# A conditional stencil with attention pooling on one core: neighbours read from the loaded tile, the rest added in PSUM, x1 turned by every fourth column

**Trace summary.** One profiled execution on the slowest core, in us unless ns is written; L12 is line 12 of the kernel. 1 busy time (PEld: TensorE's weight loads), 2 busy tenths in 40 slices (PEclk: granted clock), 3 DMA queues, 4 the chain that ended last, 5 costly groups with the idle time before them and its releaser, 6 DMA issues.

```text
span 129.3 us, 1783 instructions
## 1 busy us (share of the span) xinstructions
PE 116.4 (90%) x460; PEld 69.2 (54%) x460; DVE 94.4 (73%) x156; ACT 84.0 (65%) x133; POOL 74.8 (58%) x86
## 2 busy tenths in 40 slices
PE   6799899399899999999909999999999999999960
PEld 5747764292457255755606455754765575466410
DVE  5769919710697699689996499769959997339770
ACT  1669966975599698769706098769887645136330
POOL 5526989999179959936991029955994610001000
PEclk9999999955999999999985699999999999999998
DMA  2999895580449977986059566964041404504564
GB/s 84 268 320 376 313 323 182 169 316 4 162 143 265 289 242 231 319 262 200 1 168 321 174 226 198 338 235 152 8 132 57 141 18 142 167 3 155 164 205 156
DMA packets 13860, 24.66 MB, mean 191 GB/s; under 512 B 1490, under 2 KB 2004, under 8 KB 13848
## 3 DMA queue, kind: packets, MB, share of 16 engines
q1 hardware_dynamic: 13836, 24.52, 58.3%
q10 hardware_dynamic: 12, 0.00, 0.0%
HBM read 16.13 MB, written 8.39 MB: 190 GB/s over the span
## 4 chain that ended last, share of the span: by engine, by line
PE 61%; DVE 12%; issue 8%; POOL 6%; ACT 4%; DMA 3%; SPq 2%; ACTq 0%; DVEq 0%; POOLq 0%
PE U L976 15%; PE hps L929 14%; PE xps L911 11%; PE tps L919 10%; PE sps L945 4%; DMA xin<-in_x 3%; POOL lr L498 3%; DVE X L662 2%; ACT xs L336 2%; POOL sq L514 2%; DVE outs L741 2%; ACT sq L343 2%; PE xps L976 1%; DVE tri L622 1%; DVE tfrow L673 1%
## 5 line engine op out<-in xcount | busy, mean ns | idle before, releaser
L498 POOL TENSOR_TENSOR lr<-xs 128x1020 f32<-128x1020 f32 (+1 forms) x16 | 29.4, 1837 | 0.0
L929 PE MATMUL hps<-x1T,W1s 128*128 128x512 f32 x64 | 29.3, 600 | 0.0
L976 PE MATMUL U<-X,M 128*128 128x512 f32 x60 | 29.0, 605 | 0.0
L662 DVE TENSOR_TENSOR X<-xps,lr 128x1024 f32<-128x1024 f32 (+1 forms) x9 | 10.5, 1165 | 19.1 <-PE xps L911 19.0
L366 ACT ACTIVATE x1T<-tps 128x512 f32<-128x512 f32 x33 | 18.1, 592 | 8.3 <-PE tps L919 7.6
L911 PE MATMUL xps<-xin,tri 128*128 128x512 f32 x38 | 22.5, 721 | 0.0
L741 DVE SCALAR_TENSOR_TENSOR outs<-U,fac,X 128x512 f32<-128x512 f32 x30 | 21.9, 731 | 0.7 <-ACT X L413 0.6
L919 PE MATMUL tps<-ident,X 128*128 128x128 f32 x132 | 19.3, 293 | 3.4 <-DVE X L654 3.2
L714 DVE COPY X<-U 1x512 f32<-1x512 f32 x28 | 18.8, 671 | 4.6 <-PE U L976 4.6
L505 POOL TENSOR_TENSOR lr<-lr,sq 128x1024 f32<-128x1024 f32 (+1 forms) x9 | 20.2, 2248 | 2.2 <-ACT sq L350 1.0
L919 PEld LDWEIGHTS tps<-ident,X 128*128 128x128 f32 x132 | 16.6, 154 | 7.9 <-issue 4.2
(11 more groups left out here) (106 smaller groups left out, 122.1 us busy)
## 6 DMA issues: line engine op xcount, KB each, us to landing
out<-outs SPq DMA_DIRECT2D x32, 252.0 KB
xin<-in_x SPq DMA_DIRECT2D x30, 256.0 KB, 3.3
ab<-in_x SPq DMA_DIRECT2D x28, 256.0 KB, 4.3
xin<-in_x SPq DMA_DIRECT2D x2, 252.0 KB
W1s<-in_L_cond_W SPq DMA_DIRECT2D x1, 256.0 KB, 4.7
xin<-in_x SPq DMA_DIRECT2D x2, 66.0 KB
out<-outs SPq DMA_DIRECT2D x2, 64.0 KB
xin<-in_x SPq DMA_DIRECT2D x6, 2.0 KB
```

Of the source, the lines that this page charges most:

```text
L498: pool.tensor_tensor(to[:, :, 1:D - 1], src[:, :, 0:D - 2], src[:, :, 2:D], ALU.add).then_inc(s_lr, 1)
L929: last = mm(hps[:, :], W1s[:, c, :], x1T[:, k % 2, c, :], start=(c == 0), stop=(c == DC - 1))
L976: mm(bank(j), weights, X1[:, i, :], start=True, stop=True).then_inc(s_U, 1)
```

**Starting point.**

| | us |
|---|---|
| three runs: lowest, median, highest | 129.27, 132.22, 132.41 |
| the profiled execution: its time | 131.05 |
| its span, first to last instruction | 129.3 |
| mean granted clock of TensorE in it | 0.943 |
| PE busy | 116.4 (90% of the span) |
| DVE busy, ACT busy, POOL busy | 94.4, 84.0, 74.8 |

**Computes.**

```python
lap_x = (left - 2.0 * y + right)          # neighbours along the 512 columns, reflected
lap_y = (above - 2.0 * y + below)         # neighbours along the 2048 rows, reflected
x1 = y + zX * lap_x + zY * lap_y + zR * y * (1.0 - y)      # one zX, zY, zR per batch
scores = jnp.tanh(x1 @ W1 + b1) @ v       # W1 is 512 x 128
p = softmax(where(mask, scores, -1e30))   # mask by the token type: prefix, postfix or all but one
out = x1 + (p @ x1) / count               # count of the allowed positions
```

**Change tried.** The parts of stage one are divided anew, and the opening is written in another order.

- POOL adds left and right from `xin` itself; `xs`, `x_scaled`, `square_scaled` and `add_square` are gone. ACT only squares (`squared`). DVE's `evict` now has two steps for an even pair: square times -zR plus the PSUM tile, back into PSUM, and `lr` times zX plus PSUM into `X1`. For an odd pair the third step takes the factor zX as well.
- Pairs 1 and 3 have `U` as their home in PSUM instead of `xps`. The sums over v and the token row move from `U` to `sps`; therefore `scores(0)` waits for `s_fast`.
- The three `tridiagonal` steps stand at the start, with `U` for what lies between; `first_pair` is gone, and pairs 0 to 3 go through `evict` ahead of the loop, the last of them ahead of `decision`.
- `carry` goes from DVE to ACT in every turn; `output` waits for it. The small copies of v, b1 and the tokens go to ACT.
- In a turn DVE now takes `evict` of the even pair between the two `middle` steps and the odd pair of the next group at the end; PE's `stencil` stands ahead of `scores`. `w1_product(0)` is cut into two halves, six warming matmuls stand at the very start, and two later groups of five are gone.
- `turn` takes every fourth column, `c:D:DC`, and `W1s` is loaded as whole rows of four W1 rows for each partition.

```diff
-                    sp.wait_ge(s_xs, q + 1)
+                    sp.wait_ge(s_lr, q + 1)
...
             load(0)
             load(1)
-            sp.dma_start(W1s[:, :, :], W1.rearrange("(c p) a -> p c a", p=P)).then_inc(s_w, 16)
-            for p in range(2, 2 * XS - 1):
+            load(2)
+            sp.dma_start(W1s[:, :, :], W1.rearrange("(p c) a -> p c a", c=DC)).then_inc(s_w, 16)
+            for p in range(3, 2 * XS - 1):
...
+            def squared(p):
...
+                if p >= 3:
+                    act.wait_ge(s_ev, p - 2)
+                nc.scalar.activation(sq[:, p % 3, 0:w, :], xin[:, p % XS, 0:w, :], ACT.Square).then_inc(s_sq, 1)
...
+                if k >= 1:
+                    carry(j)
+                    carry(j + 1)
+                if 2 * k + 6 < PAIRS:
+                    squared(2 * k + 6)
                 exp(k)
...
+                if 2 * k + 5 in ASIDE:
+                    factor_of_x(2 * k + 5)
+                if k >= 1:
+                    carry(j + 2)
+                    carry(j + 3)
                 weights(k)
...
-                src, to = xs[:, p % 2, 0:w, :], lr[:, p % 3, 0:w, :]
-                pool.wait_ge(s_xs, p + 1)
-                if p >= 4:
+                src, to = xin[:, p % XS, 0:w, :], lr[:, p % 3, 0:w, :]
+                for h in range(w):
+                    x_there(pool, p, h)
+                if p >= 3:
                     pool.wait_ge(s_ev, p - 2)
...
+                by = U[:, 0, n * P:(n + 1) * P]
+                link(vec.tensor_scalar(by, ident[:, :], cdia[:, n:n + 1], None, ALU.mult))
...
+                    vec.scalar_tensor_tensor(out=to, in0=sq[:, p % 3, 0:w, :], scalar=nzR[:, n:n + 1], in1=to,
+                                             op0=ALU.mult, op1=ALU.add).then_inc(s_sqd, 1)
+                    dve.wait_ge(s_sqd, m)
+                dve.wait_ge(s_lr, p + 1)
+                vec.scalar_tensor_tensor(out=X1[:, 2 * p:2 * p + w, :], in0=lr[:, p % 3, 0:w, :], scalar=z[:, 0, n:n + 1], in1=to,
+                                         op0=ALU.mult, op1=ALU.add).then_inc(s_ev, 1)
...
+            tridiagonal(1)
+            tridiagonal(2)
+            evict(0)
             evict(1)
+            evict(2)
             biases()
+            evict(3)
             decision()
-            evict(2)
             first_carries()
...
-                    last = nc.tensor.transpose(tps[:, i % 2, c * P:(c + 1) * P], X1[:, i, c * P:(c + 1) * P], ident[:, :])
+                    last = nc.tensor.transpose(tps[:, i % 2, c * P:(c + 1) * P], X1[:, i, c:D:DC], ident[:, :])
...
+                else:
+                    pe.wait_ge(s_fast, 1)
                 for b, i in enumerate(group(k)):
                     last = mm(sps[:, i:i + 1], hT[:, b * P:(b + 1) * P], vb[:, 0:1], start=True, stop=True)
```

More of the change, by code:

```diff
@@ L227, in inside, with home, gone @@
             return p + 1 - aside(p)
+        def home(p):
+            return U if p in (1, 3) else xps
+        def gone(p):
+            return {1: 0, 2: 1, 3: 2}.get(p, p)
         def loads_of(p, h):
@@ L332, in x_scaled @@
                 if p >= 3:
[L333 to L350, removed]
+                    act.wait_ge(s_ev, p - 2)
+                nc.scalar.activation(sq[:, p % 3, 0:w, :], xin[:, p % XS, 0:w, :], ACT.Square).then_inc(s_sq, 1)
             def factor_of_x(p):
                 n = kind(p)
-                act.wait_ge(s_ev, p)
+                for h in range(2):
+                    x_there(act, p, h)
+                act.wait_ge(s_ev, gone(p))
                 act.wait_ge(s_tri, 2)
-                nc.scalar.activation(xps[:, :, :], xin[:, p % XS, :, :], ACT.Identity,
+                nc.scalar.activation(home(p)[:, :, :], xin[:, p % XS, :, :], ACT.Identity,
                                      bias=cdia[:, n:n + 1], scale=nzR[:, n:n + 1]).then_inc(s_u, 1)
@@ L671, in tokens @@
-            def tokens():
-                dve.wait_ge(s_ti, 16)
-                vec.tensor_copy(tfrow[:, :], ti[:, :]).then_inc(s_tf, 1)
+                    m = aside(p)
+                    dve.wait_ge(s_u, m)
+                    vec.tensor_tensor(to, to, xin[:, p % XS, :, :], ALU.mult).then_inc(s_ux, 1)
+                    dve.wait_ge(s_ux, m)
+                    dve.wait_ge(s_ud, m)
+                    vec.scalar_tensor_tensor(out=to, in0=sq[:, p % 3, :, :], scalar=z[:, 1, n:n + 1], in1=to,
+                                             op0=ALU.mult, op1=ALU.add).then_inc(s_vert, 1)
@@ L744, in middle @@
             def middle(j):
-                for m in (0, 1):
-                    carry(j + m)
-                    output(j + m)
+                output(j)
+                output(j + 1)
             def ending():
@@ L903, in stencil @@
                 n = kind(p)
-                if p == 1:
-                    pe.wait_ge(s_st0, 1)
-                elif p >= 2:
-                    pe.wait_ge(s_ev, p)
-                pe.wait_ge(s_tri, n + 1)
+                pe.wait_ge(s_tri, 1 if p == 0 else 3)
+                if gone(p) >= 1:
+                    pe.wait_ge(s_ev, gone(p))
                 for h, i in enumerate(tiles_of(p)):
                     x_there(pe, p, h)
-                    last = mm(xps[:, h, :], tri[:, n, :], xin[:, p % XS, h, :], start=True, stop=True)
+                    last = mm(home(p)[:, h, :], tri[:, n, :], xin[:, p % XS, h, :], start=True, stop=True)
                 last.then_inc(s_A, 1)
@@ L928, in w1_product @@
                 for c in range(DC):
-                    last = mm(hps[:, :], W1s[:, c, :], x1T[:, k % 2, c, :], start=(c == 0), stop=(c == DC - 1))
+                    last = mm(hps[:, part], W1s[:, c, :], x1T[:, k % 2, c, part], start=(c == 0), stop=(c == DC - 1))
                 last.then_inc(s_h, 1)
@@ L993, in _ @@
             mm(col[:, 1:2], rows[:, 1, :], one[0:1, 0:1], start=True, stop=True).then_inc(s_col, 1)
-            warm(5)
             stencil(1)
+            warm(4)
             for i in (0, 1):
                 turn(i)
+            stencil(2)
             pe.wait_ge(s_vabs, 1)
@@ L1001, in _ @@
             mm(tall, unit, tfrow[:, :], start=True, stop=True).then_inc(s_v1, 1)
-            warm(5)
             for i in (2, 3):
                 turn(i)
-            stencil(2)
+            w1_product(0, slice(0, 2 * P))
+            w1_product(0, slice(2 * P, GB * P))
             for k in range(KG):
@@ L1009, in _ @@
                     turn(LAST)
-                w1_product(k)
+                if k >= 1:
+                    w1_product(k)
                 if k == KG - 1:
                     w1_last()
-                if 2 * k + 3 < PAIRS - 1 and 2 * k + 3 not in ASIDE:
-                    stencil(2 * k + 3)
                 if k + 1 < KG:
@@ L1020, in _ @@
                     pooled(j + 1)
+                if k >= 1 and 2 * k + 4 < PAIRS:
+                    stencil(2 * k + 4)
                 scores(k)
```

152 lines of the change are left out of this document (45 added, 107 removed).

**Effect.** New time over old: 0.927, so faster.

The changed kernel takes 120.72 us, the median of four runs from 120.03 to 121.97. The kernel before, timed beside it on the same chip, has 131.41 (129.27 to 132.41). The ratio is 0.927 with a 95% interval of 0.909 to 0.946: faster. The medians are over all runs, the ratios over the fast ones of each side alone (within 1.5% of the fastest of the same kernel). The forecast was 122.7 in a range of 118.0 to 134.0. The profiled execution of the changed kernel took 120.03, with a span of 118.3 and a mean granted clock of 0.994.

What follows compares the result with a forecast made beforehand. PE was taken to bound the even turns at 11.62, leaving longer turns and the opening to win. The span 129.3 - 8.5 + 0.2 = 121.0, plus 1.75 outside it, gave 122.7 us, range 118.0 to 134.0.

Steps and rivals of the forecast that it cites:

- the likeliest case: The whole kernel: a time of 122.7 us, this case alone 120.5 to 125; chance 0.40.
- rival (a): First turn: the clock holds; product 1 at 26.8, stencil 6 at 34.3, product 2 at 39.8, total 119.4 us; chance 0.22.
- The third matrix: Turn 3: DVE's two small steps take 1.80 and 2.54, PE waits 3.16, the clock falls; this longer turn can be won.
- Spread transposes, taken at 0: PE's 132 transposes from every fourth float: no extra taken, bounds nothing to 4 times 0.109 each; called the weakest step.
- rival (c): Transposes: spread loads at a quarter of the rate, +40, total 163 us, slower; decides from 0.088 more each; chance 0.10.
- (b): Transposes: spread loads at half rate, 0.109 more each, +11.1 after waits, total 130.5 or 133.8 us; chance 0.16.
- Stencil 0, taken at 2.89 with an early clock of 0 to -1.2: Opening: stencil 0 stays at 2.89, warm figure 1.72; two more warming matmuls may save 0 to 1.2, taken as 0.
- Does the clock fall again?: First turn: PE's 1.7 wait before the first scores was taken to drop the clock, scores to next product 7.75 again.
- The 7.75 itself: First turn before: first scores to next W1 product took 7.75; at full clock the same work is 3.8.
- From stencil 6 to product 2: Turn 1: PE waits 0.9 at stencil 6 (start 37.7), then 5.5 of work, product 2 at 43.2.
- The ring of 11.8 beside PE's 11.63: Loop: pairs pass one after another through the single buffer xps, 11.8 a turn; PE late by 0.17, turns 2 to 5.
- POOL's collision, 0 to +1.9, taken at 0: Opening: DVE's last small constants step might wait for POOL's 1.89 instruction, 0 to +1.9; taken as 0, it starts first.

Runs made afterwards that it cites:

- the first experiment: The kernel before, with only the third matrix made in the opening (first step in PSUM) and not in the loop: 123.79 us, ratio 0.965.
- the carries-first pair: The early opening plus ACT's last two carries ahead of the odd pair's factor: 116.83 us with every fourth column, 115.51 with neighbouring columns and W1's old layout.
- contiguous columns: The changed kernel with x1 turned by 128 neighbouring columns and W1 in its old layout: 121.43 us, ratio 0.939.
- decision late: The changed kernel with `decision` behind `first_carries`, so that the first scores wait longer: 122.66 us, measured once.
- every eighth column: The changed kernel with even tiles but the last turned from columns eight apart, weight-load rows 32 bytes apart: 121.76 us, measured once.
- the padded loop: The changed kernel with three small memsets on VectorE ahead of the odd pair's additions, each followed by a wait: 123.91 us, measured once.
- fourth output last: The changed kernel with contiguous columns and a turn's fourth output moved behind the odd pair's last addition: 126.07 us, ratio 0.967.
- the early opening: The changed kernel with the decision ahead of pair 3's additions and stencil 4 ahead of the first scores: 117.26 us, ratio 0.905.
- early opening with the late output: The changed kernel with contiguous columns, the fourth output behind the odd pair's last addition, and the early opening: 121.84 us.

**Why the prediction came out as it did.**

The class and the range held; the likeliest case was 2.0 us too slow. The profiled execution has the dates of rival (a), in part by errors that cancel.

- *The third matrix* gone from the loop: right in mechanism, and shown alone by the first experiment.
- *Spread transposes, taken at 0*: a small price, 0.0125 each against the 0.088 at which rival (c) would have decided and the 0.109 of (b). In its even turns the changed kernel doesn't pay it, since the loop hides it; the carries-first pair shows it. The line rule of the Trainium skill's "Advanced Engine Details and Errata", section "SBUF Cachelines", has the direction, a price for one access in each line. Two accesses in a line, by this rule what the full rate needs, cost the same here (211 and 213 ns), so on that point the measurement decides against it.
- *Stencil 0, taken at 2.89 with an early clock of 0 to -1.2*: it took 1.98, so the term is about -0.9, three quarters of the way to the far end of its range. With four warming matmuls instead of six the 0.9 was lost again. The decision's end, forecast 22.9, came at 21.90.
- *Does the clock fall again?* This is the step that failed. "An idle stretch of 2.03 ... was followed by 0.50 ... I take it that it falls": the wait was 1.48, and in the profiled execution the clock held. Its dates are those of (a): product 1 at 26.18 (26.8), stencil 6 at 33.87 (34.3), product 2 at 39.72 (39.8), product 5 at 75.45 (75.2). The mis-sized term is 7.75 - 4.00 = 3.8 us. That those dates agree with (a) so closely is luck: scores came 0.9 early, and turn 1 was 0.5 longer than the 13.0 that (a) has between products 1 and 2, each later turn 0.1 longer.
- *The 7.75 itself* was misread. "At full clock the same work is ... 3.8" lays all of the excess to the clock, but the kernel before had a second limit there, POOL's running sum, and the change took that away too without the prediction naming it. Where the clock did fall in the new opening, scores to product 1 took 5.5 to 5.7 in five profiles (contiguous columns, four warming matmuls, decision late, every eighth column, the padded loop) and 7.18 in one (fourth output last, clock 0.53 over the whole stretch); where it held, 4.0. So in most of these executions the fallen clock costs 1.5 to 1.7 us, and 2.1 of the 3.8 stay even then.
- *What decides whether it falls* isn't this kernel or that one. A wait of 1.48 ahead of the scores was followed by full clock in the changed kernel and by half the clock with four warming matmuls and with the padded loop. An execution has it or not, and why stays open. Where the early opening took the wait away, none of four profiles shows it, and in three of the four kernels the runs lie within 0.34 us; in the fourth, early opening with the late output, they lie 1.6 apart at mean clocks of 0.989 to 1.000.
- *From stencil 6 to product 2*: the wait there is 1.49 instead of 0.9, because it is pair 5's additions that it waits for, and the clock had not delayed PE. Turn 1 cost 13.54 against a forecast of 12.55. This is VectorE's last step of pair 5; it ends at 33.77, and stencil 6 starts at 33.87:

```profile
32.49 1.28 DVE L630 SCALAR_TENSOR_TENSOR X<-lr,z,xps 128x1024 f32<-128x1024 f32 x1
```

- *The ring of 11.8 beside PE's 11.63*: right, at 11.91, though PE's own sum is 11.83 with the spread columns, so the ring stands out by 0.08 and not by 0.17. Four runs show it from four sides: PE's work less by 0.2 leaves 11.91, VectorE's more by 0.4 makes 12.31, a shorter loop makes 11.83 and 11.63, and that is PE's sum each time.
- *POOL's collision, 0 to +1.9, taken at 0*: right. The constants' last step starts at 5.57 and POOL's wide one at 6.18.

What stays open: two of the changed kernel's four runs are 1.4 and 1.9 us longer than the other two at the same mean clock (0.995 and 0.996, against 0.994 and 0.999), so a fallen clock doesn't explain these two. Neither was profiled. The kernel with the fourth output last has the same: 124.31 and 126.13 at the same 0.993.

**What to carry to other kernels.**

Write the loop that a single buffer makes over several engines beside the busiest engine's sum: the larger is the turn, and it can exceed the sum of every engine in it; reordering one queue (here the carries ahead of the factor) then gives what taking work off PE did not. Before a big rewrite, price the irregular turns: one that was 6 us longer than its neighbours held half of this gain, and moving a few lines got it. And before you put a slow stretch down to the clock, see what PE would wait for next if it were faster: here it was a sum that stood late in POOL's queue. A short wait of PE ahead of dense work may be worth removing for more than its length: in three of the four kernels without it the runs came together as well.

**What the runs showed of the hardware.**

- The weight load of a transpose takes 152 ns on average from contiguous floats and 205 to 213 from floats 8, 16 or (half of the tiles) 32 bytes apart, with no growth along the step.
- VectorE's two small steps for a matrix took 1.80 and 2.54 in the kernel before, each until a POOL instruction ended (the earlier trace rows for the first, at 61.15; the wide one beside the second ran from 61.29 to 63.66). With the intermediate in PSUM, all the six in the opening took 0.35, four of them while POOL's wide instruction ran:

```profile
6.18 1.89 POOL L492 TENSOR_TENSOR lr<-xin 128x1020 f32<-128x1020 f32 x1
6.43 0.35 DVE L606 TENSOR_SCALAR U<-ident,cdia 128x128 f32<-128x128 f32 x1
...
6.81 0.35 DVE L607 SCALAR_TENSOR_TENSOR tri<-offd,z,U 128x128 f32<-128x128 f32 x1
7.08 0.35 DVE L606 TENSOR_SCALAR U<-ident,cdia 128x128 f32<-128x128 f32 x1
...
7.46 0.35 DVE L607 SCALAR_TENSOR_TENSOR tri<-offd,z,U 128x128 f32<-128x128 f32 x1
```

The third matrix of the first experiment, made the same way, took 0.35 and 0.35 beside POOL's wide instruction too. With all operands in SBUF and no wide POOL instruction beside them, the first two matrices of the kernel before took 0.29 and 0.35 for their two steps. So the stretch was seen only beside a running POOL instruction; that PSUM is what avoids it was not tried by itself.
